# New places for the stages of the five engines, and other orders of the waits in front of some instructions

### What is the reference?

```python
x = L0_attn_a_x                                    # 4 sequences x 1024 tokens x 128 channels, f32
x = x + attn_a(layernorm(x))                       # linear attention, 16 heads of 8
x = x + ffn(layernorm(x))                          # 2 layers, below
x = x + attn_b(layernorm(x))                       # recurrence
x = x + ffn(layernorm(x))                          # the same 2 layers again

def _layer(x, wqkv, qs, ksc, wo, lg, lb, w1, b1, w2, b2):      # in ffn, DEPTH = 2
    h = shift_token(x)
    q, k, v = split(h @ wqkv, 3)                   # 8 heads of 64
    q, k = rotary_xpos(l2norm(q) * qs, l2norm(k) * ksc)
    x = x + local_attention(q, k, v) @ wo          # softmax over a window of 64 back
    h = layernorm(shift_token(x)) * lg + lb
    a, g = split(h @ w1 + b1, 2)                   # 2 x 341
    return x + (a * gelu(g)) @ w2 + b2

def step(S, inp):                                  # in attn_b, for each of 2 heads of 64
    rt, dt, kt, vt, at, bt = inp
    sa = einsum('bhij,bhj->bhi', S, at)
    S = S * dt[:, :, None, :] + sa[..., None] * bt[:, :, None, :] + vt[..., None] * kt[:, :, None, :]
    return S, einsum('bhij,bhj->bhi', S, rt)
```

### Which lines change?

All the places in the tables of the five engines' stages are replaced by others. At some instructions that wait for several semaphores the waits change places, and a guard of a bank is now behind the wait for the data. Three waits go: the squares at the guard of the two-bank region, the factor's wait for `c_sq_done` except in the last factor, and the square's waits for `c_p_ready` always and for `c_u_ready` except at `n == 1`. The arithmetic stays. Of the tables only some rows are shown.

```diff
@@ -336,7 +336,6 @@
         self.after("c_z0", itself, "turn")
 
     def layers_12(self):
-        self.after("squares_ready", itself, "queries_keys")
         self.after("rotated", itself, "queries_keys")
         self.after("f_hidden_ready", itself, "up_value")
         self.after("b_mix_ready", itself, "mix")
@@ -474,8 +473,8 @@
                                 ALU.add).then_inc(sem["rot_summed"], 1)
 
     def scale_qk(g):
+        pool_wait("rot_summed", at(g))
         pool_wait("rnorm_ready", 2 * at(g))
-        pool_wait("rot_summed", at(g))
         nc.gpsimd.tensor_tensor(f.rot_c[:, g % 2], f.rot_c[:, g % 2],
                                 f.rnorm[:, g % 4, :].unsqueeze(2).to_broadcast([P, 16, D]),
                                 ALU.mult).then_inc(sem["qk_normed"], 1)
@@ -565,9 +564,9 @@
         invert_sums(g, 1)
 
     def sum_squares(g):
+        dve_wait("squares_ready", at(g))
         if g >= 4:
             dve_wait("rnorm_ready", 2 * at(g - 4) - 1)
-        dve_wait("squares_ready", at(g))
         nc.vector.tensor_reduce(f.ss[:, g % 4, :], f.sq[:, g % 2, :].rearrange("p (h d) -> p h d", d=D), AX.X,
                                 ALU.add).then_inc(sem["ss_summed"], 1)
 
@@ -648,8 +647,8 @@
     def gate(q):
         layer, _, width = s.groups[q]
         n = width * P
+        dve_wait("f_up_done", group_at(q))
         dve_wait("f_gelu_ready", group_at(q))
-        dve_wait("f_up_done", group_at(q))
         if q >= 2:
             dve_wait("f_down_done", group_at(q - 2))
         for c, (_, m) in enumerate(CH):
@@ -786,17 +785,18 @@
     at, group_at = s.at, s.group_at
 
     def transpose_probs(g, half):
-        wait(f"probs_ready_{half}", at(g))
         for h in range(half * H // 2, (half + 1) * H // 2):
             last = nc.tensor.transpose(mem.bank45[:, h * P:(h + 1) * P], f.probs[:, g % 4, h, :],
                                        mem.ident[:, :])
         last.then_inc(sem[f"pT_done_{half}"], 1)
 
     def transpose_probs_0(g):
+        wait("probs_ready_0", at(g))
         banks.bank4()
         transpose_probs(g, 0)
 
     def transpose_probs_1(g):
+        wait("probs_ready_1", at(g))
         banks.bank5()
         transpose_probs(g, 1)
 
@@ -834,8 +834,8 @@
         last.then_inc(sem["f_shifted"], 1)
 
     def values_by_probs(g):
+        wait("pT_ready_1", at(g))
         wait("pT_ready_0", at(g))
-        wait("pT_ready_1", at(g))
         wait("v_ready", at(g))
         wait(f"v0_ready_{g % 4}", s.v0_copies(g))
         banks.bank3()
@@ -850,7 +850,6 @@
         last.then_inc(sem["pv_done"], 1)
 
     def transpose_pairs(g, a, done):
-        wait("qk_normed", at(g))
         for c in range(4):
             last = nc.tensor.transpose(mem.bank45[:, (4 * a + c) * P:(4 * a + c + 1) * P],
                                        f.rot_c[:, g % 2, 8 * a + 2 * c:8 * a + 2 * c + 2, :],
@@ -858,10 +857,12 @@
         last.then_inc(sem[done], 1)
 
     def transpose_q(g):
+        wait("qk_normed", at(g))
         banks.bank4()
         transpose_pairs(g, 0, "qT_done")
 
     def transpose_k(g):
+        wait("qk_normed", at(g))
         banks.bank5()
         transpose_pairs(g, 1, "kT_done")
 
@@ -889,8 +890,8 @@
 
     def sims(g):
         i, n = s.place(g), f.zero_key
+        wait("kT_ready", at(g))
         wait("qT_ready", at(g))
-        wait("kT_ready", at(g))
         wait(*key_zeroed)
         banks.bank67()
         for c in range(4):
     def tensor(pe, wait, banks):
         def chunk_parts(i):
+            wait("c_hat", 2 * at(i))
             wait("c_z_ready", at(i))
-            wait("c_hat", 2 * at(i))
             banks.layers_6()
             for e in range(HB):
                 last = nc.tensor.matmul(mem.bank67[head(e), 0:PARTS], a.z[:, e, 0, :], a.hat[:, :, 1, head(e)],
...
@@ -2251,11 +2252,12 @@
         def factor(n):
             def add(i):
 
-                wait(f"c_sq_done_{i % 2}", FACTORS * (i // 2) + n + 1)
                 if n < POWERS:
                     wait(f"c_p_ready_{i % 2}", POWERS * (i // 2) + n + 1)
-                elif i >= 2:
-                    wait("c_z_done", at(i - 2))
+                else:
+                    wait(f"c_sq_done_{i % 2}", FACTORS * (i // 2) + n + 1)
+                    if i >= 2:
+                        wait("c_z_done", at(i - 2))
                 wait(f"c_u_ready_{i % 2}", FACTORS * (i // 2) + n)
                 u = a.pu[:, i % 2, (n + 1) % 2, :, 1] if n < POWERS else a.u[:, i % 2]
                 nc.vector.tensor_tensor(u, a.pu[:, i % 2, n % 2, :, 1], powers_bank(i)[:, :, 1], ALU.add) \
@@ -2323,8 +2325,8 @@
 
         def y_finished(i):
             n = out_at(i)
+            dve.wait_ge(sem["d_rstd"], 2 * n)
             dve.wait_ge(sem["d_c1"], n)
-            dve.wait_ge(sem["d_rstd"], 2 * n)
             dve.wait_ge(sem["d_bonus"], 4 * n - 1)
             for e in range(HB):
@@ -2465,9 +2467,9 @@
 
         def square(n, i):
             if n:
-                wait(f"c_u_ready_{i % 2}", FACTORS * (i // 2) + n)
-                wait(f"c_p_ready_{i % 2}", POWERS * (i // 2) + n)
                 wait(f"c_p_turned_{i % 2}", POWERS * (i // 2) + n)
+                if n == 1:
+                    wait(f"c_u_ready_{i % 2}", FACTORS * (i // 2) + n)
             else:
                 wait("c_acc", at(i))
                 if i >= 2:
@@ -2550,8 +2552,8 @@
 
@@ -2550,8 +2552,8 @@
 
         def state(c, i):
             n = NC * i + c
+            wait("c_own_ready", at(i))
             wait("c_m_ready", at(i))
-            wait("c_own_ready", at(i))
             wait("b_cleared", 4)
             banks.layers_4()
...
-            (R_TILES, (274, 275, 303, 321, 339, 350, 374, 393), square_1),
-            (R_TILES, (291, 300, 324, 337, 358, 379, 395, 415), solve),
-            (R_TILES, (91, 122, 295, 359, 376, 397, 416, 433), state_outputs_0),
+            (R_TILES, (273, 276, 297, 310, 331, 347, 370, 388), square_1),
+            (R_TILES, (285, 299, 318, 330, 355, 374, 391, 415), solve),
+            (R_TILES, (37, 57, 359, 360, 377, 397, 414, 431), state_outputs_0),
...
-                (s.item_of, (2, 6, 10, 15, 23, 32, 49, 60, 85, 91, 97, 105, 116, 129, 138, 143), early["rotate"]),
-                (s.item_of, (30, 37, 51, 59, 67, 71, 87, 90, 124, 133, 146, 148, 153, 161, 166, 171), early["update"]),
+                (s.item_of, (2, 6, 10, 16, 23, 31, 49, 57, 85, 92, 98, 105, 117, 130, 139, 144), early["rotate"]),
+                (s.item_of, (32, 39, 53, 60, 67, 70, 89, 91, 126, 133, 146, 150, 155, 162, 168, 171), early["update"]),
...
-                (s.item_of, (1, 4, 9, 14, 21, 29, 39, 54, 85, 100, 105, 111, 125, 132, 146, 152), early["queries_keys"]),
-                (s.item_of, (7, 8, 18, 31, 45, 49, 66, 78, 107, 110, 117, 134, 140, 160, 167, 170), early["values"]),
-                (s.item_of, (22, 33, 43, 50, 58, 70, 86, 90, 128, 136, 143, 150, 155, 173, 176, 183), early["transpose_probs_0"]),
-                (s.item_of, (26, 38, 51, 60, 69, 77, 94, 101, 137, 145, 159, 164, 171, 178, 186, 191), early["out_proj"]),
-                (s.group_of, (63, 80, 93, 116, 182, 194, 197, 201), early["up_gate"]),
-                (later.item_of, (402, 423, 435, 441, 452, 493, 497, 504, 510, 516), late["queries_keys"]),
+                (s.item_of, (1, 5, 9, 15, 22, 28, 40, 56, 86, 99, 104, 111, 125, 132, 146, 154), early["queries_keys"]),
+                (s.item_of, (3, 7, 16, 29, 39, 51, 70, 85, 107, 109, 113, 133, 148, 157, 166, 171), early["values"]),
+                (s.item_of, (21, 30, 44, 55, 60, 69, 89, 94, 123, 136, 144, 150, 158, 170, 175, 183), early["transpose_probs_0"]),
+                (s.item_of, (31, 41, 50, 63, 73, 78, 96, 100, 135, 145, 160, 164, 169, 178, 185, 190), early["out_proj"]),
+                (s.group_of, (61, 79, 90, 116, 181, 191, 196, 200), early["up_gate"]),
+                (later.item_of, (400, 421, 433, 445, 454, 493, 497, 505, 509, 516), late["queries_keys"]),
...
```

More of the change, by code:

```diff
@@ L2115, in scalar @@
         return [
[L2116 to L2130, removed]
+            (R_TILES, (207, 227, 236, 246, 262, 273, 290, 304), partial(hats, 1)),
+            (R_TILES, (8, 225, 249, 250, 256, 265, 282, 295), block_diagonal),
+            (R_TILES, (216, 228, 238, 253, 266, 280, 292, 306), solved),
+            (R_TILES, (204, 206, 223, 229, 247, 257, 269, 285), power(0)),
+            (R_TILES, (12, 55, 88, 203, 218, 235, 240, 252), r_by_head),
+            (R_TILES, (213, 220, 234, 244, 264, 274, 284, 301), turned),
+            (R_TILES, (208, 209, 226, 237, 251, 263, 275, 289), power(1)),
+            (R_TILES, (186, 193, 196, 205, 215, 224, 242, 258), exps),
+            (R_TILES, (219, 231, 245, 259, 268, 287, 297, 307), own),
+            (R_TILES, (210, 217, 230, 241, 255, 267, 277, 293), power(2)),
+            (R_TILES, (147, 254, 270, 271, 281, 294, 305, 311), outputs),
+            (R_TILES, (211, 222, 233, 248, 261, 276, 288, 303), partial(hats, 0)),
```

(134 more changed lines are left out.)

265 lines of the change are left out of this document (77 added, 188 removed).

### What did one profiled run look like?

One profiled execution on the slowest core, in us unless ns is written; L12 is line 12 of the kernel. 1 busy time (PEld: TensorE's weight loads), 2 busy tenths in 40 slices (PEclk: granted clock), 3 DMA queues, 4 the chain that ended last, 5 costly groups with the idle time before them and its releaser, 6 DMA issues.

```text
span 536.7 us, 14493 instructions; the slowest of 8 cores (528.4 to 536.7 us)
## 1 busy us (share of the span) xinstructions
PE 440.6 (82%) x5626; PEld 316.4 (59%) x5626; DVE 393.8 (73%) x1089; ACT 311.4 (58%) x920; POOL 302.1 (56%) x415
## 2 busy tenths in 40 slices
PE   0936477999897888989799668888997999877996
PEld 0636135668674666778455346666654577545785
DVE  3344579987769888647848887987778984669845
ACT  0330039878756887772239855674442986357961
POOL 2513478875457659634244978552477783158831
PEclk9967699999999999999999975999898999989999
DMA  7930001010001000200000000000000210000000
GB/s 226 298 116 1 0 21 41 21 41 23 10 1 40 22 21 21 50 3 1 2 0 2 1 2 3 4 4 5 3 2 1 61 25 9 20 20 22 21 11 26
DMA packets 11124, 16.12 MB, mean 30 GB/s; under 512 B 2352, under 2 KB 6320, under 8 KB 10928
## 3 DMA queue, kind: packets, MB, share of 16 engines
q1 hardware_dynamic: 11056, 15.20, 10.5%
HBM read 8.57 MB, written 0.33 MB: 17 GB/s over the span
## 4 chain that ended last, share of the span: by engine, by line
PE 52%; DVE 20%; ACT 10%; issue 5%; POOL 1%; DVEq 0%; ACTq 0%; POOLq 0%
PE bank L809 7%; PE bank L919 6%; PE bank L846 5%; PE bank L886 4%; PE bank L791 4%; DVE rot_c L589 3%; PE bank L819 3%; PE bank L901 2%; ACT probs L756 2%; PE bank L879 2%; PE bank L2485 2%; ACT L90 2%; DVE logits L541 2%; DVE rot_s L590 2%; PE bank L855 2%
## 5 line engine op out<-in xcount | busy, mean ns | idle before, releaser
L756 ACT ACTIVATE probs<-logits,neg_max 128x128 f32<-128x128 f32 x208 | 81.0, 395 | 12.0 <-DVE neg_max L546 11.9
L456 POOL TENSOR_TENSOR probs<-probs,sums 128x512 f32<-128x512 f32 x52 | 53.7, 1040 | 32.9 <-DVE sums L558 32.7
L473 POOL TENSOR_TENSOR rot_c<-rot_c,rot_s 128x1024 f32<-128x1024 f32 x26 | 61.3, 2358 | 7.9 <-DVE rot_s L591 7.9
L809 PE MATMUL bank<-wqkv,hT 128*128 128x512 f32 x104 | 57.6, 681 | 8.6 <-DVE rot_s L591 4.2
L479 POOL TENSOR_TENSOR rot_c<-rot_c,rnorm 128x1024 f32<-128x1024 f32 x26 | 49.4, 1901 | 12.1 <-ACT rnorm L735 10.9
L706 ACT ACTIVATE sq<-bank 128x1024 f32<-128x1024 f32 x26 | 26.5, 1020 | 44.8 <-PE bank L809 44.6
L919 PE MATMUL bank<-hnT,w 128*128 128x256 f32 (+1 forms) x168 | 39.2, 371 | 3.9 <-DVE rot_s L591 3.1
L756 ACT ACTIVATION_READ_ACCUMULATOR probs<-logits,neg_max 128x1 f32 x208 | 40.0, 192 | 0.0
L541 DVE TENSOR_TENSOR logits<-bank,mask 128x512 f32<-128x512 f32 x52 | 35.3, 679 | 4.0 <-PE bank L901 3.8
L546 DVE TENSOR_REDUCE neg_max<-logits 128x4 f32<-128x512 f32 x52 | 35.7, 686 | 1.8
L791 PE MATMUL bank<-ident,probs 128*128 128x128 f32 x208 | 31.7, 279 | 6.4 <-POOL probs L456 3.0
(11 more groups left out here) (297 smaller groups left out, 1133.1 us busy)
## 6 DMA issues: line engine op xcount, KB each, us to landing
v<-v SPq DMA_DIRECT2D x48, 128.0 KB, 2.3
wqkv<-in_wqkv_dram SPq DMA_DIRECT2D x1, 1536.0 KB, 13.4
rope_raw<-in_rope_dram SPq DMA_DIRECT2D x1, 1024.0 KB, 8.4
w<-in_w_dram SPq DMA_DIRECT2D x1, 682.0 KB, 13.9
a_x<-in_x_own_dram SPq DMA_DIRECT2D x2, 256.0 KB, 4.7
x_res<-in_x_ring_dram SPq DMA_DIRECT2D x1, 512.0 KB, 9.7
wo<-in_wo_dram SPq DMA_DIRECT2D x1, 512.0 KB, 15.2
a_weights<-in_a_w_dram SPq DMA_DIRECT2D x1, 448.0 KB, 4.8
```

The lines of the kernel that those rows point to most:

```text
L456: nc.gpsimd.tensor_tensor(f.probs[:, g % 4, heads], f.probs[:, g % 4, heads], f.sums[:, g % 4, 1, heads].unsqueeze(2).to_broadcast([P, H / ...
L473: nc.gpsimd.tensor_tensor(f.rot_c[:, g % 2], f.rot_c[:, g % 2], f.rot_s[:, g % 2], ALU.add).then_inc(sem["rot_summed"], 1)
L756: last = nc.scalar.activation(f.probs[:, g % 4, h, :], f.logits[:, g % 2, h, :], ACT.Exp, bias=f.neg_max[:, g % 4, h:h + 1], accum_out=f.s ...
L809: last = nc.tensor.matmul(mem.bank12[:, a * 512:(a + 1) * 512], f.hT[:, c0:c0 + P], mem.wqkv[:, s.layer(g), a * 512:(a + 1) * 512], start= ...
```

### How fast was the old version?

| what | value |
|---|---|
| the kernel before, three runs | 538.87, 559.52 and 570.90 us, median 559.52 |
| profiled execution | 538.49 us |
| its span, slowest core (5) | 536.7 us (cores 528.4 to 536.7) |
| busy: TensorE | 440.6 us, 82% |
| busy: VectorE, ScalarE, GpSimd | 393.8, 311.4 and 302.1 us (73, 58, 56%) |
| issue, share of the chain that ended last | 5% |

### What happened to the run time?

Run time went down by 2.6%.

The kernel after took 524.83 us (median of four runs, 523.93 to 526.41). Its ratio to the kernel before is 0.9735, 95% interval 0.9711 to 0.9758: 2.65% faster, 14 us from 538.9. The ratio is taken without the runs of before at 559.52 and 570.90 us and that of after at 526.41, in which the cores of a die ran at a lower clock.

The account below looks back on a forecast made before the run. The prediction took TensorE to bound the kernel from 55 us on. From 538.9 us it took 4 us for the new order and nothing for the waits, giving 534.9, rounded to 535, with a range of 528 to 542 us.

Parts of the forecast that it names:

- TensorE bounds the kernel, and what can be won is its idle time.: From 55 us to the end: TensorE busy 412.2 of 482 us, 70 idle; only part of those and VectorE, ScalarE links winnable.
- Four us net from all orders: Both passes over the layers: the new order repairs some waits, makes others; 4 us net, an eighth of 50 idle us.
- No single wait is large.: TensorE's idle time is made of short waits, such as 4.2 us in 5, 3.0 in 5 and 5.1 in 6.
- The changes of the waits give nothing, within 2 us.: Semaphore waits: late-first swaps cost, dropped waits give it back; together nothing, within 2 us either way.
- The other side: Recurrence: its waits grow by a quarter of their 20 us, late-first waits add 2 us, giving about 544 us.
- The stretch before 55 us is untouched.: Start of the kernel, before 55 us: the change leaves this stretch as it was.

### Why the direction was right and the size was not

The main cause of the gain is the order of the first pass over the two layers, taken as a whole. With nothing else changed, the second layer of that pass, from the transpose of the ninth item to the mixing, took 109.0 us in place of 117.6, with 102.6 in place of 105.0 us of TensorE busy; the kernel took 532.19 us, 1.2% less (interval 0.8 to 1.5). With all places changed and the old waits it took 527.1 us, 2.2% less. The kernel after takes 524.83 us, 2.65% less than before. That it is the order is shown; which stages' moves within it carry the 8.6 us is open.

- *TensorE bounds the kernel, and what can be won is its idle time.* The place of the gain was right, the bound too narrow. In the second layer TensorE's idle time fell by 6.0 us, but the stage by 8.25: its busy time fell as well, from 105.0 to 102.9 us, with the same matmuls. VectorE's idle time fell by 7.6 us. So idle time of TensorE was no upper bound for the gain; why its busy time fell is not shown.
- *Four us net from all orders, about an eighth of the 50 idle us of the two passes less what is given back.* This is the step that failed. I took one share for all stages, and no row stood behind the share; nor did the 50 us count what the mixing could give. Measured, the second layer alone gave 8.25 us between the two profiled cores, the mixing 2.7, and the first layer and the recurrence nothing. The forecast gain was 4 us and the measured one 14; the time of 524.8 us lies 3 us below the range of 528 to 542.
- *No single wait is large.* Right, and no ground for a small gain. Waits off TensorE changed by more than those on it: in the second layer GpSimd's for VectorE's sums fell from 19.9 to 9.1 us and ScalarE's for the row maxima from 4.1 us to at most 1.6, while GpSimd's for the rotation grew from 2.8 to 7.9.
- *The changes of the waits give nothing, within 2 us.* The size was right, by luck: with the waits alone changed the kernel took 538.7 us against 539.2, 0.27% less (interval 0.02 to 0.53). The mechanism was wrong. I held that every wait stands by itself, and that one put first and met last leaves the others to be executed behind it. In the compiled program the wait written first rides on the instruction and the others stand ahead of it, as the semaphores recorded with each instruction show, so it is the last to be met. With the changed waits VectorE's separate wait instructions were held for 433 ns at most, where one was held for 1,714, and TensorE had 238 where it had 277; the longest of TensorE's, 2,386 ns where it was 1,804, got no shorter. The Trainium skill, in "Perfetto Trace Analysis", section "DVE / Act Engine Instruction", has an instruction go into a wait queue with its semaphores while the sequencer goes on to decode the next; a wait instruction ("Sequencer-only Instruction") holds the sequencer itself. By that, the wait that is met last is best carried by the instruction; no run here separates the swaps' own gain from the noise: with the swaps alone the ratio was 1.000 (0.996 to 1.004).
- *The other side: the recurrence's waits grow, 544 us in all.* (Its 5 and 2 us on top of 538.9 are 546.) The recurrence kept its length, 84.2 us in both profiled cores, with 14.5 us of idle time where it had 16.4. But a cost did fall there, of another kind: its granted clock was 0.80 where it had been 0.86 (medians of eight cores: 0.805 and 0.835). With the order of the first pass alone changed, and the recurrence as before, the recurrence took 87.6 us where it had taken 84.3 (medians of eight cores, one run each), 3.3 of the 8.6 us that the stage ahead of it had gained.
- *The stretch before 55 us is untouched.* Right for the program. It still took 51.6 to 56.7 us on the cores of one run of the kernel before, by how long the clock stood at its lower level there, and that spread is more than the gain that I had forecast. I had taken the clock as given.

Of what was won on the way, a part was lost to the clock. With the order of all but the first pass changed alone, the kernel took 539.02 us, ratio 0.9991 (0.9966 to 1.0017), though its mixing took 42.9 us in place of 45.1. On one of its cores the stretch from the second pass to the end took 147.9 us at a granted clock of 1.00, on another of the same run 153.5 at 0.95. Over cores of equal mean clock, 0.94, this kernel is 3.0 us shorter than before, that with the new first pass alone 11.2 and that with both 13.7. So the parts of the change add at equal clock, within a microsecond or two, and seem not to in the time of the slowest core (1.2 and 0.1% against 2.2%).

The two layers of the first pass show why it has to be the whole order. With only the second layer's stages in the new order that layer took 115.5 us; with only the first layer's, 126.4 us, and TensorE stood for 4.5 us before a single item's transposes shortly after the orders met; with both, 109.0 us; with neither, 117.6.

### What carries over to other kernels?

Orders of a software pipeline over several engines are one object. One layer's new order was worth 2.0 us in its stage, the other's cost 8.8, and both together gave 8.6; so a new order is judged whole, cut at the same instructions in both traces, stage by stage. Of several waits in front of an instruction, the one that is met last belongs, as I read the traces, where the compiler puts it on the instruction (here: written first), and a wait that another one implies is dropped; the two together were worth 0.27% here. Before parts are added up, the granted clock of their stages is compared, on cores of the same run too, and that of the stages behind them.

### What did the runs show of the hardware that I had not expected?

- Same program, same run, other cores: the recurrence took 92.0 us on a core with a granted clock of 0.74 in it and 84.7 on one with 0.82. The lower share is more time at 1.2 GHz in place of 2.4: 47.7 us of it and 30.7. In the stage before, the mixing, TensorE had been busy for nine tenths of the time; the recurrence is made of some 2,050 small matmuls with 14 to 16 us of idle time among them, and the clock fell within 6 us of its start in the trace of every kernel here, on all but two of the cores (there 16 us before it). The Trainium skill, "TensorE: Matmul & The Clock Gate", section "HAM oscillation — how this bites in real kernels", describes a kernel whose array falls to the lower clock in its gaps again and again; these traces agree that the clock falls where the work is broken up, though here between matmuls and not while a transfer is awaited.
- On one chip the granted clock read 0.81 for 100 us of the first pass, and the first layer took 93.3 us instead of 82.6. The kernel before took 552.3 us there and 539.2 on another chip. The records there hold 0.8125 on all eight cores, for 107 to 116 us without a break. The Trainium skill, "TensorE: Matmul & The Clock Gate", section "Seeing it yourself", names a limiter that takes a whole die to 13/16 of the clock; 13/16 is 0.8125, so the number agrees, and nothing here shows what set it off or why one chip met it and the other didn't.
- A separate wait instruction took 51 ns in TensorE's queue, 21 in VectorE's and 17 in ScalarE's and GpSimd's when it was met at once, and it can carry two semaphores.
